# Transformer block with top-2 experts: the expert stage in 39 written-out units of 256 rows, w1 streamed per unit

**Profiler page.** How to read it: one execution, slowest core, us unless ns; L and a number is a source line. 1 busy time by engine, 2 the same in 40 slices (tenths; PEclk the granted TensorE clock), 3 DMA queues, 4 the chain that set the end, 5 groups by cost and what they waited for, 6 DMA issues and landing times.

```text
span 885.7 us, 18339 instructions
## 1 busy us (share of the span) xinstructions
PE 755.6 (85%) x5873; PEld 517.3 (58%) x5874; DVE 537.3 (61%) x1557; ACT 417.8 (47%) x829; POOL 360.8 (41%) x518
## 2 busy tenths in 40 slices
PE   3287998998999999999999996507999999999992
PEld 2144555554555555546555543306888888888891
DVE  5277766876977887787768756543444444444441
ACT  2124665564764745655654663303444444444440
POOL 4803233235335344353362377141444344444442
PEclk9678999999999999999999997657999999999996
DMA  4867638477297187276477353122443444444342
GB/s 113 161 77 132 133 70 155 66 114 179 45 189 141 44 168 133 59 134 122 78 153 177 121 170 119 48 96 56 76 74 66 71 75 74 71 71 71 66 62 29
DMA packets 88948, 89.91 MB, mean 102 GB/s; under 512 B 10898, under 2 KB 84500, under 8 KB 88884
## 3 DMA queue, kind: packets, MB, share of 16 engines
q1 hardware_dynamic: 75380, 71.03, 38.0%
q0 software_dynamic: 13504, 18.03, 12.7%
HBM read 52.65 MB, written 35.99 MB: 100 GB/s over the span
## 4 chain that ended last, share of the span: by engine, by line
PE 43%; DVE 21%; DMA 18%; issue 6%; ACT 5%; SPq 3%; POOL 2%; POOLq 1%; DVEq 0%; ACTq 0%
DMA out_rows<-y_sb,rows_sb 12%; DVE mx L1010 8%; PE ps L700 5%; PE ps L500 5%; PE ps L538 5%; PE ps L718 5%; PE ps L576 4%; PE ps L479 4%; PE ps L523 4%; DMA k_stack<-parts_d 3%; ACT probs L795 2%; PE ps L502 2%; DVE stats L936 2%; SPq L351 2%; PE ps L591 2%
## 5 line engine op out<-in xcount | busy, mean ns | idle before, releaser
L1010 DVE TENSOR_REDUCE mx<-ps 128x1 f32<-128x512 f32 (+3 forms) x352 | 222.9, 638 | 117.9 <-PE ps L502 116.7
L795 ACT ACTIVATE probs<-ps 128x512 f32<-128x512 f32 x320 | 188.2, 598 | 182.1 <-PE ps L523 179.0
L1391 POOL TENSOR_SCALAR_AFFINE_SELECT probs<-probs 128x256 f32<-128x256 f32 (+1 forms) x320 | 124.1, 395 | 234.7 <-ACT probs L795 233.8
L1478 POOL DMA_INDIRECT out_rows<-y_sb,rows_sb x72 | 112.3, 1560 | 176.4 <-DMA out_rows<-y_sb,rows_sb 118.7
L500 PE MATMUL ps<-k_stack,q_stack 96*128 96x256 bf16 (+3 forms) x512 | 143.7, 316 | 35.2 <-DMA k_stack<-parts_d 20.0
L523 PE MATMUL ps<-q_stack,k_stack 99*128 99x512 bf16 (+3 forms) x512 | 123.1, 303 | 2.9 <-ACT probs L795 2.9
L538 PE MATMUL ps<-probs,v_aug 128*32 128x256 f32 (+1 forms) x1536 | 111.6, 364 | 1.7 <-POOL probs L1391 1.6
L500 PEld LDWEIGHTS ps<-k_stack,q_stack 96*128 96x128 bf16 x512 | 50.8, 100 | 98.9 <-DVE mx L1010 45.9
L502 PE MATMUL ps<-mask_bf,ident_bf 128*128 128x128 bf16 x512 | 103.3, 227 | 0.0
L1302 DVE TENSOR_TENSOR eT_lo<-ps,eT_hi 128x256 fp32r<-128x256 f32 x72 | 30.6, 425 | 111.3 <-ACT eT_hi L896 111.3
L718 PE MATMUL ps<-w_hi,hT_hi 128*128 x288 | 86.5, 300 | 1.1 <-DVE hT_lo L1309 1.1
(11 more groups left out here) (160 smaller groups left out, 1388.9 us busy)
## 6 DMA issues: line engine op xcount, KB each, us to landing
parts_d<-parts SPq DMA_DIRECT2D x32, 384.0 KB, 3.9
q_stack<-parts_d SPq DMA_DIRECT2D x96, 128.0 KB, 4.4
k_stack<-parts_d SPq DMA_DIRECT2D x96, 128.0 KB, 7.3
rows_sb<-rows_d SPq DMA_DIRECT2D x72, 129.0 KB, 2.0
x_in<-in_L_attn_x SPq DMA_DIRECT2D x8, 512.0 KB, 9.1
x_res<-in_L_attn_x SPq DMA_DIRECT2D x8, 512.0 KB, 5.4
out_rows<-x_res SPq DMA_DIRECT2D x8, 512.0 KB, 5.4
q_stack<-in_L_ffn_w SPq DMA_DIRECT2D x4, 1024.0 KB, 5.9
```

The source lines that it names most:

```text
L795: act.activation(probs[:, g % 2, u, :], ps[:, BANK_ST + u % 2, :], ACT.Exp, scale=SCALE).then_inc(exp_done, 1)
L1010: dve.tensor_reduce(mx[:, i, h:h + per], bank.rearrange("p (h k) -> p h k", h=per), AX, ALU.max).then_inc(max_taken, 1)
L1391: pool.affine_select(out=view, in_=view, compare_op=ALU.is_ge, fill=0.0, base=0, pattern=pattern, channel_multiplier=-1).then_inc(masked, 1)
L1478: pool.indirect_dma_start(out, bass.IndirectOffsetOnAxis(ap=rows_sb[:, s, D + 1:D + 2].bitcast(U32), axis=0), y_sb[:, s, :], None, compute ...
```

**Starting point.**

| | before |
|---|---|
| profiled execution | 887.44 us |
| span of its trace | 885.7 us |
| TensorE matmul busy | 755.6 us (85%) |
| VectorE busy | 537.3 us (61%) |
| ScalarE busy | 417.8 us (47%) |
| GpSimd busy | 360.8 us (41%) |
| first matmul of the first expert layer | 603.9 us |
| start of the last add on GpSimd | 878.95 us |
| 72 adds, L1478, mean time of one on GpSimd | 1560 ns |
| data moved in 700 to 760 us | 71 GB/s mean |

**Reference program.**

```python
x = x + attention(layernorm(x))            # 16 heads of 16, causal
tokens  = layernorm(x).reshape(4096, 256)
logits  = tokens @ router_w.T              # 8 experts
vals, idx = top_k(logits, 2); weights = softmax(vals)
h   = gelu(einsum('td,edf->etf', tokens, w1))   # w1: 8 x 256 x 512
out = einsum('etf,efd->etd', h, w2)             # w2: 8 x 512 x 256
x = x + sum(weights * out[of the two experts chosen])
```

**Change tried.** The stage is written out as 39 units of 256 rows instead of a loop over 72 tiles of 128. The first layer is made transposed: w1 is the held operand and the transposed rows are streamed, so the hidden values come out with the hidden dimension on the partitions. w1 is loaded again for each unit (512 KB) and split there; w2 is loaded and split ahead of the stage, during the last sequence. Rows have 5 buffers of 256. The adds count on two semaphores, by the parity of the unit: a unit waits for the adds of two units before, and, by the table, for those of the unit before where that belongs to another expert. Its two adds don't wait for each other.

```diff
-NSLOT = 8
-NTILE = -(-(TOK * 2 // P + NE) // NSLOT) * NSLOT
+NSLOT = 5
+NUNIT = (TOK * 2 + NE * (UR - 1)) // UR      # UT = 2, UR = UT * P
...
+def adds_of(i):
+    return 16 + 16 * UT * (i // 2 + 1)
...
# SyncE
+            def load_w1(i):
+                expert = sp.value_load(tab_row[0:1, TAB * i + 1:TAB * i + 2], min_val=0, max_val=NE - 1)
+                wait(sp, h_full, 2 * (i - 2))
+                sp.dma_start(w1_raw[:, i % 3], w1[bass.ds(expert, 1)].rearrange("e (k p) f -> p (e k) f", p=P)).then_inc(w1_loaded[i % 3], 16)
+            load_w1(0)
+            for i in range(NUNIT):
+                row = sp.value_load(tab_row[0:1, TAB * i:TAB * i + 1], min_val=0, max_val=DUMMY)
+                if i >= NSLOT:
+                    sp.wait_ge(added[(i - NSLOT) % 2], adds_of(i - NSLOT))
+                sp.dma_start(rows_sb[:, i % NSLOT, :, :],
+                             rows_d[bass.ds(row, UR), :].rearrange("(t p) r -> p t r", p=P)).then_inc(rows_loaded[i % NSLOT], 16)
+                if i + 1 < NUNIT:
+                    load_w1(i + 1)
...
# TensorE
+            def up(i):
+                pe.wait_ge(w1_split, i + 1)
+                pe.wait_ge(eT_ready, i + 1)
+                terms = [(w, a, k) for k in range(KD) for w, a in ((w1_hi, eT_hi), (w1_hi, eT_lo), (w1_lo, eT_hi))]
+                for f in range(KF):
+                    if f % 2 == 0:
+                        wait(pe, gelu_done, 2 * (i - 2) + f // 2 + 1)
+                    o = ps[:, BANK_H + 2 * (i % 2) + f // 2, (f % 2) * UR:(f % 2 + 1) * UR]
+                    for t, (w, a, k) in enumerate(terms):
+                        mm = pe.matmul(o, w[:, i % (2 if w is w1_hi else 3), k, f * P:(f + 1) * P], a[:, i % 2, k, :], start=(t == 0), stop=(t == len(terms) - 1))
+                    if f % 2:
+                        mm.then_inc(h_full, 1)
-            def h_transposes(i, s):
...
+            for i in range(NUNIT):
+                up(i)
+                if i + 2 < NUNIT:
+                    rows_transposes(i + 2)
+                if i:
+                    down(i - 1)
+            down(NUNIT - 1)
...
# ScalarE
+            for i in range(NUNIT):
+                gelu(i, 0)
+                hidden_high(i, 0)
+                gelu(i, 1)
+                if i + 2 < NUNIT:
+                    rows_high(i + 2)
+                hidden_high(i, 1)
+                if i + 2 < NUNIT:
+                    w1_high_part(i + 2)
...
# VectorE
+            for i in range(NUNIT):
+                hidden_low(i, 0)
+                if i + 2 < NUNIT:
+                    rows_low(i + 2)
+                hidden_low(i, 1)
+                if i + 2 < NUNIT:
+                    w1_low_part(i + 2)
+                if i:
+                    unit_out(i - 1, 0)
+                    unit_out(i - 1, 1)
...
# GpSimd
+            for i in range(NUNIT):
+                wait(pool, added[i % 2], adds_of(i - 2))
+                hold(pool, added[1 - i % 2], pool.value_load(tab_row[0:1, TAB * i + 2:TAB * i + 3], min_val=16,
+                                                             max_val=8 * UT * P))
+                for r in range(UT):
+                    pool.wait_ge(y_ready, UT * i + r + 1)
+                    pool.indirect_dma_start(out, bass.IndirectOffsetOnAxis(ap=rows_sb[:, i % NSLOT, r, D + 1:D + 2].bitcast(U32), axis=0),
+                                            y_sb[:, i % NSLOT, r, :], None, compute_op=ALU.add).then_inc(added[i % 2], 16)
```

More of the change, by code:

```diff
@@ L49 @@
 MROWS = SROWS + NPART
-CAP = TOK + P
+UT = 2
+UR = UT * P
+CAP = TOK + UR
 DUMMY = NE * CAP
 ROW = D + 2
-NSLOT = 8
-NTILE = -(-(TOK * 2 // P + NE) // NSLOT) * NSLOT
+NSLOT = 5
+NUNIT = (TOK * 2 + NE * (UR - 1)) // UR
 TAB = 3
@@ L61 @@
 ROUTE_STEPS = ROUTE_A + ROUTE_B
+TABLE_STEPS = 21
 MAGIC = float(0x5F3759DF)
@@ L224, in block_kernel @@
         tab_i = sb("tab_i", [P, TAB], I32)
+        past_i = sb("past_i", [P, 2], I32)
         places = ExitStack()
@@ L256, in block_kernel @@
+        hT_lo = sb("hT_lo", [P, 2, KF, UR], F32R)
+        w1_hi = sb("w1_hi", [P, 2, KD, FF], F32R)
+        free_part = sb("free_part", [P, KD, FF])
         w2_hi = sb("w2_hi", [P, NE, KF, D], F32R)
[L258 to L268, removed]
+        rows_sb = sb("rows_sb", [P, NSLOT, UT, ROW])
+        y_sb = sb("y_sb", [P, NSLOT, UT, D])
+        hT_hi = sb("hT_hi", [P, 2, KF, UR], F32R)
+        eT_hi = sb("eT_hi", [P, 2, KD, UR], F32R)
+        eT_lo = sb("eT_lo", [P, 2, KD, UR], F32R)
+        room = stacks[:, :, :, :, :].rearrange("p a s h t -> p (a s h t)").bitcast(F32)
@@ L270, in block_kernel @@
+        at_w1, at_hT = NE * KF * D, NE * KF * D + 3 * KD * FF
+        w2_raw = room[:, 0:at_w1].rearrange("p (e k d) -> p e k d", e=NE, k=KF)
+        w1_raw = room[:, at_w1:at_hT].rearrange("p (i k f) -> p i k f", i=3, k=KD)
+        hT = room[:, at_hT:at_hT + 2 * KF * UR].rearrange("p (i k r) -> p i k r", i=2, k=KF)
+        tab_row = mxT[0:1, 0, :].bitcast(I32)
         ps = ctx.enter_context(nc.psum_tensor("ps", [P, 8, 512], F32))
         BANK_S, BANK_ST, BANK_O, BANK_MV, BANK_MA = 0, 2, 4, 5, 7
-        BANK_X, BANK_H, BANK_TH, BANK_Y = 0, 2, 4, 6
+        BANK_X, BANK_H, BANK_Y = 0, 2, 6
@@ L275, in block_kernel @@
         parts_d = dram("parts_d", (2, 2, NPART, H, DH, T), BF16)
-        rows_d = dram("rows_d", (DUMMY + P, ROW))
-        tab_d = dram("tab_d", (P, TAB), I32)
+        rows_d = dram("rows_d", (DUMMY + UR, ROW))
+        tab_d = dram("tab_d", (NUNIT, TAB), I32)
         w_loaded = sem("w_loaded")
@@ L308, in block_kernel @@
         table_step = sem("table_step")
+        parity_made = sem("parity_made")
         pads_written = sem("pads_written")
         table_stored, table_ready = sem("table_stored"), sem("table_ready")
-        experts_loaded = [sem(f"experts_loaded{i}") for i in range(NE // 2)]
+        w2_loaded = [sem(f"w2_loaded{i}") for i in range(NE // 2)]
+        w1_loaded = [sem(f"w1_loaded{i}") for i in range(3)]
         rows_loaded = [sem(f"rows_loaded{i}") for i in range(NSLOT)]
-        high_split, low_split = sem("high_split"), sem("low_split")
+        w2_high, w2_split = sem("w2_high"), sem("w2_split")
+        w1_high, w1_split = sem("w1_high"), sem("w1_split")
         eT_full, eT_high, eT_ready = sem("eT_full"), sem("eT_high"), sem("eT_ready")
         h_full, gelu_done = sem("h_full"), sem("gelu_done")
-        hT_full, hT_high, hT_ready = sem("hT_full"), sem("hT_high"), sem("hT_ready")
+        hT_high, hT_ready = sem("hT_high"), sem("hT_ready")
         y_full, y_ready = sem("y_full"), sem("y_ready")
-        added = sem("added")
+        added = [sem(f"added{i}") for i in range(2)]
         x_v = x.rearrange("b (t p) d -> b p t d", p=P)
@@ L387, in body @@
                     sp.wait_ge(st_full, ST_UNITS * NG * (B - 1))
-                    load_experts(1)
+                    for q in range(NE // 2):
+                        load_w2(q)
                 if core:
@@ L425, in _ @@
                 end = sp.value_load(pad_i[0:1, e:e + 1], min_val=e * CAP, max_val=e * CAP + TOK)
-                sp.dma_start(rows_d[bass.ds(end, P), :], pad[:, :]).then_inc(pads_written, 16)
-            sp.wait_ge(table_step, 19)
-            sp.dma_start(tab_d, tab_i[:, :]).then_inc(table_stored, 16)
+                sp.dma_start(rows_d[bass.ds(end, UR), :].rearrange("(t p) r -> p t r", p=P),
+                             pad[:, :, :]).then_inc(pads_written, 16)
+            sp.wait_ge(table_step, TABLE_STEPS)
+            sp.dma_start(tab_d, tab_i[0:NUNIT, :]).then_inc(table_stored, 16)
             sp.wait_ge(table_stored, 16)
-            sp.dma_start(tab_row[:, :], tab_d.rearrange("(o i) c -> o (i c)", o=1)).then_inc(table_ready, 16)
+            sp.dma_start(tab_row[:, 0:NUNIT * TAB], tab_d.rearrange("(o i) c -> o (i c)", o=1)).then_inc(table_ready, 16)
             sp.wait_ge(table_ready, 16)
@@ L435, in _ @@
             sp.wait_ge(pads_written, 16 * NE)
[L436 to L448, removed]
+            sp.wait_ge(added[0], 16)
+            sp.wait_ge(added[1], 16)
+            def load_w1(i):
[11 more added lines that the diff above has]
+                    load_w1(i + 1)
+            sp.wait_ge(added[(NUNIT - 1) % 2], adds_of(NUNIT - 1))
+            sp.wait_ge(added[NUNIT % 2], adds_of(NUNIT - 2))
             for q in range(2):
@@ L693, in rows_transposes @@
                 mm.then_inc(eT_full, 1)
-            def up(i, s, expert):
+            def up(i):
+                pe.wait_ge(w1_split, i + 1)
                 pe.wait_ge(eT_ready, i + 1)
[L697 to L703, removed]
@@ L705, in h_transposes @@
-            def h_transposes(i, s):
[L706 to L713, removed]
-                terms = [(a, w, k) for k in range(KF) for a, w in ((hT_hi, w2_hi), (hT_lo, w2_hi), (hT_hi, w2_lo))]
[L715 to L721, removed]
@@ new lines, in down @@
+            def down(i):
+                expert = pe.value_load(tab_row[0:1, TAB * i + 1:TAB * i + 2], min_val=0, max_val=NE - 1)
```

(165 more changed lines are left out.)

94 lines of the change are left out of this document (27 added, 67 removed).

**Predicted.** The five row buffers were expected to bind, at about 6.7 us a unit: 604 + 39 x 6.7 + 10 us for the last adds = 875 us, range 848 to 903; without the buffer wait 852 us.

**Effect.** Slower: a run takes 3.8% more time than it did.

The kernel became slower: 919.17 us (median of 4 runs) against 887.62 us, a ratio of 1.038, 95% interval 1.036 to 1.041. The profiled execution took 919.01 us with a span of 917.1 us, 31.4 us more than before. One of the four executions of the kernel before took 1774.43 us, which nothing here explains; the other three took 886.6 to 888.0 us.

The account below looks back on a forecast made before the run.

Parts of the forecast that it names:

- The work of TensorE per unit: Expert stage: 24 + 24 matmuls of 256 columns and four row transposes make 2 x 2.83 + 0.44 = 6.1 us a unit.
- The five row buffers bind: Expert stage: chain of scaled output, two adds and row load takes about 16.5 us; two units give 15; unit about 6.7.
- What the stream of w1 does to the adds: Expert stage: w1 transfers of 512 KB compete with the adds (3.5 us to landing) and row load (2.0 us or more).
- The strongest way to a slower end: Expert stage: w1 transfers delay adds and rows by 1.5 us a unit; period 7.5 us, time 907 us; slower 0.13.
- The ends of the stage: Expert stage starts at 604 us; the last adds take 10 us after the units, the tail of late adds shrinking.
- The gain from the split semaphores: Expert stage: adds of one expert no longer wait for each other (3.5 us each before), so the late tail shrinks.
- The count: Expert stage: 39 units at 6.1 us are 238 us against 72 tiles x 3.47 = 250 us.

**Why the prediction was wrong.**

Predicted were 875 us, range 848 to 903; measured 919.17 us. What was forecast to bind, the loop in which a row buffer is given back, is what bound; its length was put too short, and with it the time of a unit.

- **The main cause of the slowdown**, by the runs: the rows of a unit are loaded only after the adds of five units before have landed, and that loop holds the period (the time from one unit of 256 rows to the next) at 7.7 us where TensorE needs 6.2. With a sixth row buffer alone the kernel took 889.0 us instead of 919.2, with the output scaled ahead of the low split of w1 alone 887.4 us; either takes the whole loss against the kernel before away. With the sixth buffer and the rows of a unit issued ahead of its w1 it took 866.9 us, faster than before by 2.4% (95% interval 2.0 to 2.9%), with the same bytes to move. The bandwidth of the DMA engines is not the cause, and the splitting of w1 is none by its amount: with nearly all loads of w1 left out and every split kept the kernel took 894.9 us. But one split, the low one, lies in the loop, because it stands ahead of the scaling of the output.
- **The work of TensorE per unit** was put at 6.1 us. It is 6.16 us, shown when nothing else binds (873.8 us without the stream and with six buffers). Right.
- **The five row buffers bind**: right in kind. This is the step that failed, and it failed in size. The chain from the start of a first layer to the rows of two units later was put at about 16.5 us, and the unit at 6.7 us, with 3.5 us for the landing of an add and 2.0 us "or more" for the rows. In the trace that chain takes 18.4 us (719.08 to 737.44 us). The landing of the add on which it hangs took 5.58 us and the rows 2.7 us. The 3.5 us were low even for the kernel before, where the row taken was one of the shorter ones and the median is 3.8. The sum also slipped: 16.5 us against the 15 that TensorE takes over the same stretch is 1.5 us more in two units, so 6.85 us a unit and not 6.7, which is 6 us of the whole. The loop in the trace, from one load of rows to the load that depends on it: 3.92 us from the row transposes to the scaling of the output, 0.76 to the first add, 1.86 to the second, 5.58 to its landing, 0.17 on SyncE, 2.78 for the rows and 0.04 to the transposes, in all 15.11 us or 7.56 a unit; the starts of the row loads show 7.55.
- **What the stream of w1 does to the adds** was said in the prediction ("while w1 transfers of 512 KB compete"), and no number was put to it in the 875 us. Without the stream an add lands in 3.8 us and the kernel takes 894.9 us, so this term is worth 24 us (one run). The Trainium skill, in "DMA: Bandwidth & Descriptors", section "Queues, rings and completion order", says that each of the 16 engines takes turns between the queues that have work for it, a packet at a time, so that two queues share it. That agrees with the trace: adds and w1 are on different queues (q0 and q1 of the profile), and in 700 to 760 us the median add becomes 1.4 us longer, not as long as the whole transfer of w1 of 4.4 us.
- **The strongest way to a slower end** was a period of 7.5 us by adds and rows that w1 delays, and 907 us. This is nearly what happened. It was held unlikely (0.13 for slower by over 2%), although the traffic could be worked out ahead: 512 KB of w1 in each unit of some 6 us beside about as much for rows and adds, which doubles the 71 GB/s of before. The trace after shows 141 GB/s in 700 to 760 us.
- **The ends of the stage.** The start was put at 604 us and is 606.6; the tail of the last adds at 10 us and is 14.8, against 16.1 before, so it hardly shrank. The adds of the last unit wait for those of the unit before to land: in the trace the last two units' adds start at 901.59 and 907.91 us. Together 7.4 of the 42 us of error in the span. The period makes up nearly all of the rest: 39 x (7.58 - 6.7) = 34 us.
- **The gain from the split semaphores**, by which the adds of one expert no longer wait for each other. From 620 us on the wait of GpSimd for landed adds fell to 15.6 us, from 116.2 us before. But their landing now stands in the loop of the row buffers, which is longer than the TensorE work it spans. This is where the expected gain went.
- **The count.** 39 units of 256 rows are 78 tiles' worth against 72. This was in the sum, and at 6.16 us a unit it is still 240 us against the 265.7 of before; the kernel with six buffers and the rows issued ahead of w1 showed 242.4.

**What to carry to other kernels.**

For each ring of buffers write down the loop that gives a buffer back (last use, transfer out, landing, transfer in, first use), divide it by the number of units it spans, and compare it with the work of the busiest engine; here one buffer less, or a 1.2 us instruction in the loop, cost some 30 us. Take the transfers of that loop at their length under the new traffic, not at the one in the old trace. When many buffers are fixed, look at what a small urgent load stands behind in its queue: the same loads in another order were worth 22 us with six buffers, and 4 us with five.

**What the runs showed of the hardware that I had not expected.**

- A load of 258 KB took 2.7 us to land when it was issued some 5 us behind the load of w1 (in the kernel after, at 714.46 and 719.70 us), and 4.8 us at the median (6.1 us in one case) when it was issued 1.15 us behind 512 KB on the same queue. In the kernel that issues the rows first it was 3.3 us. The Trainium skill, in "DMA: Bandwidth & Descriptors", section "Queues, rings and completion order", says that the DMAs SyncE issues go to one row of rings, and that each DMA engine consumes the descriptors in ring order. The traces agree: the large load takes 4.3 us at the median, so 3.2 us of it are left when the small one is issued, and the small one becomes 2.1 us longer at the median and up to 3.4.
- The landing of an indirect add of 128 rows moves with the stream of w1 and with when the add is issued. Medians over 620 to 840 us: 3.8 us before and without the stream, 4.4 us with it, 4.1 us when the output was scaled ahead of the low split; with six buffers 3.9 us without the stream, 4.4 with it, and 4.9 with the rows issued ahead of w1. In 700 to 760 us the kernel after had 5.2 us, and 4.2 with the output scaled first. What sets the single value, no run isolates.
- Holding w1 and streaming 256 columns costs TensorE hardly more than 512 columns at a time: 24 matmuls take 2.88 us with 24 weight loads, where 12 of 512 columns took 2 x 1.39 = 2.78 us before.
- Four waits of TensorE for rows in the kernel after, of 1.86, 2.86, 2.63 and 1.47 us, were followed by a fall of its granted clock from 1.00 (the upper level, 2.4 GHz). Behind them the matmuls of 256 columns were 0.214 us apart instead of 0.118 (the lower level, 1.2 GHz). Waits of 1.56 and 1.61 us at 616 and 631 us were not followed by one. The 24 matmuls behind two of the falls took 4.55 and 4.64 us instead of 2.84. That is why the granted clock was 0.94 in 620 to 680 us and in 800 to 860 us, and 1.00 in between. By these two lengths four falls cost some 7 us of the 919, and by the period (7.71 us over all, 7.55 at full clock) some 5 us; both are estimates. With six buffers and the rows issued ahead of w1, where TensorE waits for nothing, the clock was 1.00 from 620 to 800 us. So a part of what the loop costs is paid through the clock; no run separates it.
